# Two output projections moved into the last batch's steps, the cross stage's last norms moved behind it, and a first maximum put ahead of norms

### Which function is being tuned?

```python
x = x + _mha(_ln(x), ctx, ctx)                    # cross attention to 64 keys, 16 heads
z = _ln(x)
q_d, kv_d = rms(z) @ q_d_w, rms(z) @ kv_d_w       # L0: latent attention, 16 heads, causal, rotary
h = z + softmax(causal(q @ k.T)) @ v @ o_w
x = x + h + moe(rms(h))                           # 1 shared and 7 routed experts, top 2
x = x + softmax(mask(_ln(x) @ ctx.T)) @ ctx       # L1: attention to memory tokens
x = x + moe32(_ln(x))                             # 32 experts, top 8
```

### What was edited?

Three things. The scales of batches 1 to 3 are computed by GpSimd at the start of `front`; `cross` computes those of batch 0 alone. The norms of batch 1 come in two halves behind the first maxima, not ahead of all of them. The last batch's first two output projections run after its own steps 20 and 24, with their residuals on VectorE after steps 22 and 26, and its last projection goes to PSUM bank 0, not 3.

```diff
+def two_norms(g, own, m, var, mv, rstd, rms, tiles):
+    var, spread, rstd, rms, power = var[:, tiles], mv[:, tiles, 1], rstd[:, tiles], rms[:, tiles], m["power"][:, tiles]
+    own.run(g.tensor_tensor(rstd, var, power, ALU.pow))
+    own.run(g.tensor_tensor(rms, rstd, rstd, ALU.mult))
+    own.run(g.tensor_tensor(rms, rms, spread, ALU.mult))
+    own.run(g.tensor_tensor(rms, rms, m["eps"][:, tiles], ALU.add))
+    return g.tensor_tensor(rms, rms, power, ALU.pow)
...
@@ cross, GpSimd
             pool.wait_ge(S["var"], 1)
-            own.run(g.tensor_tensor(rstd[:, :], var[:, :], m["power"][:, :], ALU.pow))
-            own.run(g.tensor_tensor(rms[:, :], rstd[:, :], rstd[:, :], ALU.mult))
-            own.run(g.tensor_tensor(rms[:, :], rms[:, :], mv[:, :, 1], ALU.mult))
-            own.run(g.tensor_tensor(rms[:, :], rms[:, :], m["eps"][:, :], ALU.add))
-            own.run(g.tensor_tensor(rms[:, :], rms[:, :], m["power"][:, :], ALU.pow))
+            own.run(two_norms(g, own, m, var, mv, rstd, rms, slice(0, TPB)))
@@ cross, VectorE
                 stats_of(x(t), t, mv[:, t, :])
+                if b == 0:
+                    own.wait()
+                    v.tensor_scalar(var[:, 0:TPB], mv[:, 0:TPB, 1], EPS, None, ALU.add).then_inc(S["var"], 1)
             own.wait()
-            v.tensor_scalar(var[:, :], mv[:, :, 1], EPS, None, ALU.add).then_inc(S["var"], 1)
+            own.run(v.tensor_scalar(var[:, TPB:TILES], mv[:, TPB:TILES, 1], EPS, None, ALU.add))
@@ front
+        OUT_BANK = lambda b, n: 0 if (b, n) == (LAST, LAST) else 3
@@ front, GpSimd
-            g.memset(r["prob"][:, :, :], -1.0).then_inc(S["zeroed"], 1)
+            g.memset(r["prob"][:, :, :], -1.0).then_inc(S["scales"], 1)
             pool.sem_inc(S["sent"], 1)
+            own = Steps(pool, S["scales"], 1)
+            two_norms(g, own, m, var, mv, rstd, rms, slice(TPB, TILES)).then_inc(S["scales"], 1)
@@ front, VectorE: normed, residual, between, and the order of the steps
                 dve.wait_ge(S["z"], n)
+                if n == TPB:
+                    dve.wait_ge(S["scales"], 6)
...
-                v.tensor_tensor(h[:, t, :], h[:, t, :], ps[:, 3, :], ALU.add).then_inc(S["hres"], 1)
+                v.tensor_tensor(h[:, t, :], h[:, t, :], ps[:, OUT_BANK(b, n), :], ALU.add).then_inc(S["hres"], 1)
...
+                if b == LAST and s in (22, 26):
+                    residual(LAST, s // 4 - 5)
...
-            for t in range(TPB):
-                normed(1, t)
             maxima(*UNITS[0])
             for at in range(len(UNITS) + 4):
                 if at + 1 < len(UNITS):
                     maxima(*UNITS[at + 1])
+                if at < 2:
+                    normed(1, 2 * at)
+                    normed(1, 2 * at + 1)
...
-            for n in range(TPB):
+            for n in range(2, TPB):
                 residual(LAST, n)
@@ front, TensorE: output, between, and the end
             def output(b, n):
-                t = QUERY_ORDER[n]
+                t, bank = QUERY_ORDER[n], OUT_BANK(b, n)
                 pe.wait_ge(S["attd"], b * TPB + n + 1)
-                take(3, "hres", b * TPB + n + 1)
+                take(bank, "hres", b * TPB + n + 1)
                 for k in range(DC):
-                    last = mm(ps[:, 3, :], att_t[:, t, k, :], w_o[:, k, :], start=(k == 0), stop=(k == DC - 1))
+                    last = mm(ps[:, bank, :], att_t[:, t, k, :], w_o[:, k, :], start=(k == 0), stop=(k == DC - 1))
                 last.then_inc(S["oproj"], 1)
...
+                if b == LAST and s in (20, 24):
+                    output(LAST, s // 4 - 5)
...
-            for n in range(TPB):
+            for n in range(2, TPB):
                 output(LAST, n)
```

More of the change, by code:

```diff
@@ L298, in write_runs, with cross @@
         pool.indirect_dma_start(table, bass.IndirectOffsetOnAxis(m["run_at"][:, b, t:t + 1], 0), ids, None).then_inc(m["listed1"], 16)
-def cross(nc, a, m, c, dram, s_init, x_first, mv, rstd, rms, weights):
+def two_norms(g, own, m, var, mv, rstd, rms, tiles):
[5 more added lines that the diff above has]
+    return g.tensor_tensor(rms, rms, power, ALU.pow)
+def cross(nc, a, m, c, dram, s_init, x_first, mv, var, rstd, rms, weights):
     ctx = ExitStack()
@@ L324, in cross @@
         stats, mv_q, var_q, rstd_q = sb("stats", [P, TILES, 6]), sb("mv_q", [P, BATCH, 2]), sb("var_q", [P, BATCH]), sb("rstd_q", [P, BATCH])
-        var = sb("var", [P, TILES])
         xn, xn_t = sb("xn", [P, BATCH, D]), sb("xn_t", [P, BATCH, DC, P])
@@ L547, in front @@
         mv, rstd, rms = sb("mv", [P, TILES, 2]), sb("rstd", [P, TILES]), sb("rms", [P, TILES])
-        cross(nc, a, m, c, dram, s_init, x, mv, rstd, rms, [
+        var = sb("var", [P, TILES])
+        cross(nc, a, m, c, dram, s_init, x, mv, var, rstd, rms, [
             (w_kvd[:, :, :], a["L0_ffn_kv_d_w"].rearrange("(c p) n -> p c n", p=P)),
@@ L582, in front @@
         r["slot"], r["entry"] = m["slot0"], m["entry0"]
-        names = ("zeroed z zt zts kvd qd kvds qds pp pr pv_ qkp qkr vs tq tk qts kts qls kls x_in x_back st ntop pexp pt pta ptb pv rden rdt rdts "
+        names = ("scales z zt zts kvd qd kvds qds pp pr pv_ qkp qkr vs tq tk qts kts qls kls x_in x_back st ntop pexp pt pta ptb pv rden rdt rdts "
                  "attd hres acc oproj var2 rms2 hn hnt hnts logit lgs lge masked ranked slotted scattered sent rows_out dve").split()
@@ L1005, in between @@
                     normed(b + 2, s // 2 - 11)
+                if b == LAST and s in (22, 26):
+                    residual(LAST, s // 4 - 5)
                 if done >= 0 and s == 30:
                     route(done, 3)
-            dve.wait_ge(S["zeroed"], 1)
+            dve.wait_ge(S["scales"], 1)
             for t in range(TPB):
```

### Where does the old version spend its time?

How to read it: one execution, slowest core, us unless ns; L and a number is a source line. 1 busy time by engine, 2 the same in 40 slices (tenths; PEclk the granted TensorE clock), 3 DMA queues, 4 the chain that set the end, 5 groups by cost and what they waited for, 6 DMA issues and landing times. The chain is left out here.

```text
span 1843.5 us, 34150 instructions
## 1 busy us (share of the span) xinstructions
PE 1551.7 (84%) x8796; PEld 1179.9 (64%) x8797; DVE 1360.9 (74%) x2776; ACT 1043.0 (57%) x1969; POOL 786.0 (43%) x542
## 2 busy tenths in 40 slices
PE   4577899898887599999938717999999999999991
PEld 2445667666574477777626516887778778778880
DVE  6735867767675476666548856999899999989992
ACT  1123645535361366666524305888888888888870
POOL 5100010110303323555401124777888887878881
PEclk9587999999998699999967657999999999999995
DMA  9115537354440534765462244878888889888778
GB/s 341 71 48 117 112 70 183 74 121 93 83 116 26 178 126 137 172 136 102 74 211 95 104 127 95 209 178 177 186 193 175 183 185 213 213 212 183 130 124 299
DMA packets 169996, 270.55 MB, mean 147 GB/s; under 512 B 20416, under 2 KB 96192, under 8 KB 168192
## 3 DMA queue, kind: packets, MB, share of 16 engines
q0 software_dynamic: 49008, 117.24, 32.1%
q1 hardware_dynamic: 120896, 152.18, 28.9%
HBM read 153.72 MB, written 89.06 MB: 132 GB/s over the span
## 5 line engine op out<-in xcount | busy, mean ns | idle before, releaser
L1598 DVE TENSOR_TENSOR moe_w_lo<-moe_w_up,moe_w_hi 128x1536 fp32r<-128x1536 f32 (+1 forms) x216 | 408.8, 1893 | 13.1 <-ACT moe_w_hi L1477 13.1
L1477 ACT ACTIVATE moe_w_hi<-moe_w_up 128x1536 fp32r (+3 forms) x216 | 344.0, 1593 | 8.1 <-issue 8.1
L1418 POOL DMA_INDIRECT moe_rows<-moe_rows,moe_ids x200 | 314.2, 1571 | 67.2 <-issue 58.5
L1693 PE MATMUL psum<-moe_w_hi,moe_rows_hi 128*128 128x384 f32 (+1 forms) x864 | 323.2, 374 | 5.7 <-DVE moe_rows_lo L1592 5.6
L1694 PE MATMUL psum<-moe_w_lo,moe_rows_hi 128*128 128x384 f32 (+1 forms) x864 | 304.8, 353 | 0.0
L1695 PE MATMUL psum<-moe_w_hi,moe_rows_lo 128*128 128x384 f32 (+1 forms) x864 | 304.7, 353 | 0.0
L1719 PE MATMUL psum<-moe_w_down,moe_hid_t 128*128 (+1 forms) x544 | 268.6, 592 | 1.9 <-DVE moe_tail_t L1586 1.3
L1434 POOL DMA_INDIRECT moe_sum<-moe_res,moe_ids x100 | 169.1, 1691 | 101.4 <-ACT moe_res L1520 49.6
L1434 POOL DMA_INDIRECT moe_other<-moe_res,moe_ids x100 | 167.7, 1677 | 91.2 <-ACT moe_res L1520 29.9
L1592 DVE TENSOR_TENSOR moe_rows_lo<-psum,moe_rows_hi 128x512 fp32r<-128x512 f32 x216 | 148.9, 690 | 55.0 <-issue 41.0
L719 ACT ACTIVATE prob<-psum,neg_top 128x128 f32<-128x128 f32 (+3 forms) x256 | 133.5, 529 | 85.6 <-DVE neg_top L849 75.7
(11 more groups left out here) (282 smaller groups left out, 2816.1 us busy)
## 6 DMA issues: line engine op xcount, KB each, us to landing
moe_w_up<-in_L_ffn_w_gate SPq DMA_DIRECT2D x32, 384.0 KB
moe_w_up<-in_L_ffn_w_up SPq DMA_DIRECT2D x32, 384.0 KB
q_st<-q_hi SPq DMA_DIRECT2D x64, 128.0 KB, 2.9
k_st<-k_hi SPq DMA_DIRECT2D x64, 128.0 KB, 3.0
k_st<-k_lo SPq DMA_DIRECT2D x64, 128.0 KB, 3.1
q_st<-q_lo SPq DMA_DIRECT2D x64, 128.0 KB, 3.0
moe_w_down<-in_L_ffn_w_down SPq DMA_DIRECT2D x32, 256.0 KB
moe_w_down<-in_L_ffn_w_down SPq DMA_DIRECT2D x64, 128.0 KB
```

Source lines behind the costliest of these rows:

```text
L1418: pool.indirect_dma_start(rows[u][:, :], None, d["rows"], bass.IndirectOffsetOnAxis(ids[:, t:t + 1], 0)).then_inc(gathered[u], 16)
L1477: sc.activation(w_hi[u % SPLITS][:, :], w_up[:, bass.ds(at * DC, DC), :].rearrange("p a n -> p (a n)"), ACT.Copy).then_inc(T["wh"], 1)
L1598: v.tensor_tensor(w_lo[u % SPLITS][:, :], w_up[:, bass.ds(at * DC, DC), :].rearrange("p a n -> p (a n)"), w_hi[u % SPLITS][:, :].bitcast(F ...
L1693: mm(ps[:, 2 + i, 0:2 * I], hi, w_h, start=(k == 0), stop=False)
```

### How long did it take before?

| what | us |
|---|---|
| median of 3 runs (lowest, highest) | 1848.33 (1837.07, 1850.67) |
| profiled execution: its own time, its span | 1845.35, 1843.5 |
| TensorE busy | 1551.7 (84%) |
| VectorE busy | 1360.9 (74%) |
| ScalarE busy | 1043.0 (57%) |
| GpSimd busy | 786.0 (43%) |
| 470 to 580 us: TensorE busy, granted clock | 90.52, 0.91 |
| 580 to 612 us: TensorE busy, granted clock | 21.46, 0.71 |
| 612 to 700 us: TensorE busy, granted clock | 73.74, 0.86 |

### What was expected?

Chains of waits between engines were taken to bound the kernel in three stretches, whose gains add up: 5.9 + 4 + 3.7 = 13.6 us, so 1848.3 - 13.6 = 1835 us, range 1826 to 1846.

### Faster or slower?

About level: a run takes 0.41% less time than it did.

The changed kernel takes 1838.96 us (median of 20 runs, 1826.54 to 1845.37), the kernel before 1847.49 us (20 runs, 1837.07 to 1855.79): 8.5 us less by the medians. The ratio of the runs is 0.9959 with a 95% interval of 0.9942 to 0.9976; the quotient of the two medians, 0.9954, lies inside it. The profiled execution spans 1837.9 us, against 1843.5 before.

What follows compares the result with a forecast made beforehand.

Steps and rivals of the forecast that it cites:

- End of the cross stage: End of cross: GpSimd computes only batch 0's four columns, the last hidden-state stores then hold the stage; 5.9 us freed.
- First maximum in front of the norms: Start of attention: first exponentials start about 5 us earlier, norms still delay the first copies of probabilities; 4 us taken.
- The last batch's projections: Last batch: two of four projections leave the tail, costing nearly 7.2 us in the steps; GpSimd bounds the tail; 3.7 us gained.
- The way to slower: First mixture's start: granted clock falls from 0.86 under 0.71, TensorE's 73.7 us grow by about 15 us, time 1850 us.

### Why was the prediction right, and where it was not?

The main cause of the measured gain is the shorter end of the cross stage, which lets the next stage start 5.6 us earlier. With that part alone the kernel runs at 0.9954 of the time before (0.9931 to 0.9977), the whole change at 0.9959 (0.9942 to 0.9976), and the change without it at 1.0006 (0.9985 to 1.0027). The time fell inside the predicted range (1838.96 us in 1826 to 1846), but the sum of 13.6 us was too large against 8.5 measured, and two of its three terms, together 7.7 us, did not hold. That the time still fell inside is in part luck: the range was 20 us wide, and the one term that held would have met it alone.

Eight kernels were profiled once each: the two kernels, the change with the cross stage's new end alone, the change without that end, and four cut off behind the second stage (the kernel before; the changed kernel; the changed kernel with the last batch's projections put back, and with the norms put back, too).

- *End of the cross stage, 5.9 us: right.* The prediction was that GpSimd would no longer hold the stage, but the last stores of hidden states, landed at 85.1 us, so that the next stage starts 5.9 us earlier. The next stage's first instruction moved from 93.69 to 88.08 us, 5.6 us earlier, and stood at 86.2 to 87.7 us in all the other kernels with this part, at 93.4 to 93.5 in those without. The stores were issued by 83.50 us, 0.4 later than before, and took 2.0 to land: 85.5, and the passage to the next stage another 2.6 (2.7 before). VectorE, which ended at 84.53 us, only 1.0 before the landing, would be the next bound. The twelve remaining columns ran beside batch 0's norms and flips (powers of 2.27 and 2.56 us) and nobody waited for them.
- *First maximum in front of the norms, 4 us: right in batch 0, wrong for the kernel.* The prediction was that ScalarE gets its first maximum earlier and that 4 us of this remain. From the stage's first instruction to batch 0's second norm the four kernels with the maximum in front took 177.6 to 178.0 us, the four without it 180.3 to 182.5: a mean of 177.8 against 181.5, 3.8 us. It is waiting time: TensorE was idle for 25.7 to 26.2 us of it against 29.1 to 29.6. What the prediction left out is that time gained early is kept only if the stretches behind it run as before. In the next one, up to batch 1's routing logits, the four with the maximum in front took 151.2 to 154.5 us and the four without it 142.3 to 146.4 for the same matmuls, at granted clocks of 0.90 to 0.92 against 0.95 to 0.99. TensorE's idle time was 12.6 to 13.5 us in all eight and its busy time 138.4 to 141.6 us against 129.3 to 133.8, and with the clock taken out (duration times clock) all eight are 139 to 141 us. So the difference lies in the clock at which the matmuls ran and not in longer waits. On the mean it is 7.1 us, more than the 3.8 gained. The Trainium skill, "TensorE: Matmul & The Clock Gate", section "What's actually happening", has a gate of two levels, 1.2 and 2.4 GHz, set by how busy the engine has been recently; the two levels agree with the short windows of these traces (1.00 and 0.50). The same section says that the number of matmuls at the low level at a kernel's start varies from run to run of one kernel, which no run here shows. That eight of eight profiles sort by the place of the maximum is an association; why the shift lengthens the fall was not shown.
- *The last batch's projections, 3.7 us: right in mechanism, mis-sized, nearly nothing.* The prediction was that two of the last batch's four output projections leave the tail, which GpSimd's scatter and sums then bound, and cost 7.2 us in the steps. The tail was nearly as forecast: from the slots of batch 2 to the last hidden norm 20.6 us by the prediction's bound and 20.93 measured, against 31.48 before. GpSimd's four sums ended at 593.79 us, and VectorE's variance, behind the two projections that stayed, at 594.00: the two paths were level. The steps were priced too low: the stretch from batch 2's logits to its slots grew from 40.27 to 48.50 us, 8.2, both at full clock, of which 6.6 are more busy time of TensorE and 1.6 more idle time. Each projection stands in TensorE's queue ahead of the next scores, and VectorE waited 3.07 and 4.42 us for them. In the cut kernels the same stretch grew from 40.25 us (projections put back) to 49.54, 9.3, in part at a lower clock (1.00 and 0.97). From batch 2's logits to the last hidden norm the three profiles with the projections moved took 69.4 to 70.9 us, the five without 69.5 to 72.7. About 1 us of the mean (70.2 against 71.1) is left, less than either group spreads.
- *The way to slower, a lower clock in the first mixture's start, priced at 15 us:* it did not come there (from 616 to 700 us 0.88 before, 0.89 after), but a lower clock came in batch 1, where it cost 9.0 us in the pair of profiles before and after.

What stays open: how much of the medians' 8.5 us, beyond the 5.6 us that the rows show, is gain. A gain of 5.6 us is a ratio of 0.9970, which lies in both intervals, and single runs of one kernel differ by 19 us (1826.54 to 1845.37). In single profiles the earlier start is not carried through unchanged: the kernel with the shorter cross end alone led the kernel before by 6.1 us at the second stage's first instruction, by 7.7 at the first mixture's first transfer (615.8 us before), by 4.4 at the second mixture's first transfer (1082.1 us before) and by 8.7 over the span.

### What carries over to other kernels?

Where a stage ends when its last engine ends, look for work at its end that only a later part of the next stage needs, and move it behind the boundary: that gain (5.6 us of 1848) is the one that the times show. Work that leaves a tail for a stretch in which its engine has only 0.3 us free per pair of steps pays there about what it saves: 10.6 us saved in the tail and 8.2 paid in the steps in the pair before and after, 8.2 and 9.3 in a pair of cut kernels. And compare stages by several profiles, with the granted clock and TensorE's idle time beside them: one pair showed no gain at all at the end of the stage that was changed, though the medians did.

### What did the runs show of the hardware?

The same pause of TensorE was followed by a fall of its granted clock in one execution and by none in another. The kernel before, cut off behind its second stage, and the changed kernel both wait 1.26 us for the same VectorE instruction (start us, duration us, engine, line, operation; in brackets the idle time and its releaser):

```profile
296.75 0.63 PE L1053 MATMUL psum<-const_sb,h 128*128 128x128 f32 x4 [1.26 <-DVE q_lo L891]
```

```profile
287.18 1.08 PE L1073 MATMUL psum<-const_sb,h 128*128 128x128 f32 x4 [1.26 <-DVE q_lo L908]
```

In the 5 us windows around it (columns: busy us and instructions of TensorE, its weight loads, VectorE, ScalarE and GpSimd, then granted clock, DMA share, GB/s), in the same order, TensorE is busy for 3.74 of 5 us with the pause:

```profile
295.00:300.00 5.00, 3.74 (x28) 2.62 (x24) 3.58 (x8) 1.37 (x6) 0.00 (x0) 1.00 0.59 158
```

```profile
285.00:290.00 5.00, 3.74 (x28) 3.02 (x28) 3.03 (x7) 1.30 (x5) 0.00 (x0) 0.69 0.71 187
290.00:295.00 5.00, 5.00 (x24) 2.99 (x25) 1.74 (x4) 1.26 (x3) 0.00 (x0) 0.50 0.94 282
295.00:300.00 5.00, 5.00 (x19) 3.64 (x18) 1.17 (x3) 1.28 (x4) 0.00 (x0) 0.50 0.75 133
```

In the first the clock stayed at full, in the second it fell to half for over 10 us, in which TensorE is shown as busy throughout. The pause comes in all eight kernels profiled, 1.26 to 1.61 us long. With the norms ahead of the first maximum the clock then stayed at full in two and was at half for about 7 us in two; with the maximum in front it was at half for about 14 us in all four (estimates from the granted clock of 4 us windows). Over the whole stretch of batch 1 falls of the clock cost from 1.4 us (142.34 x 0.01) to 15.4 us (154.48 x 0.10), estimates from the duration and the granted clock; the largest is more than any part of this change was to bring.

A power on GpSimd took 1.01 us for 128x4, 2.27 to 2.56 us for 128x12 and 2.91 us for 128x16 elements: by the first and the last about 0.16 us per column and a fixed 0.4 us, an estimate that gives 2.28 us for 128x12.
